# Products of two constant tables between the routing stage's real ones on TensorE

**Trace summary.** One profiled execution on the slowest core, in us unless ns is written; L12 is line 12 of the kernel. 1 busy time (PEld: TensorE's weight loads), 2 busy tenths in 40 slices (PEclk: granted clock), 3 DMA queues, 4 the chain that ended last, 5 costly groups with the idle time before them and its releaser, 6 DMA issues. The chain is left out here.

```text
span 1417.0 us, 19527 instructions
## 1 busy us (share of the span) xinstructions
PE 1305.9 (92%) x7151; PEld 1128.9 (80%) x7151; DVE 834.1 (59%) x1784; ACT 600.5 (42%) x909; POOL 449.2 (32%) x344
## 2 busy tenths in 40 slices
PE   4999989999999999999998799899999737999996
PEld 3788777778888888888887799788888626989985
DVE  4775488766665454465535223676777466676662
ACT  2433355556665554463432323433233222555562
POOL 1000265645654566575432112021121101121121
PEclk9999999999999999999999899999999955999998
DMA  7443467777886766777633664432322115789893
GB/s 196 178 149 129 152 209 199 196 205 234 230 238 197 212 186 190 192 242 178 193 114 127 210 205 140 140 119 82 132 84 98 54 62 192 211 258 257 237 273 58
DMA packets 85008, 246.45 MB, mean 174 GB/s; under 512 B 16716, under 2 KB 31403, under 8 KB 84925
## 3 DMA queue, kind: packets, MB, share of 16 engines
q1 hardware_dynamic: 46588, 138.31, 30.2%
q0 software_dynamic: 20912, 69.79, 21.0%
q10 hardware_dynamic: 17424, 37.25, 7.1%
HBM read 181.38 MB, written 63.93 MB: 173 GB/s over the span
## 5 line engine op out<-in xcount | busy, mean ns | idle before, releaser
L2342 PE MATMUL acc<-W,xh_all 128*128 128x512 f32 x640 | 255.0, 398 | 0.0
L2343 PE MATMUL acc<-W,xh_all 128*128 128x512 f32 x640 | 250.2, 391 | 0.0
L757 POOL DMA_INDIRECT W<-h_d,edge_cols x170 | 169.6, 998 | 175.2 <-PE mB L2242 132.0
L2345 PE MATMUL acc<-W,xl_all 128*128 128x512 f32 x640 | 197.9, 391 | 0.0
L1091 DVE SCALAR_TENSOR_TENSOR W<-W,edge_cols 128x500 fp32r<-128x500 f32 x170 | 114.2, 735 | 109.7 <-ACT W L1842 109.6
L746 POOL TENSOR_TENSOR xl_all<-raw,xh_all 128x1024 fp32r<-128x1024 f32 x40 | 96.1, 2402 | 215.7 <-ACT xh_all L1778 215.0
L1842 ACT ACTIVATE W<-W,edge_cols 128x500 fp32r<-128x500 f32 x170 | 106.5, 703 | 120.2 <-PE mB L2242 115.3
L2345 PEld LDWEIGHTS acc<-W,xl_all 128*128 128x128 f32 x640 | 120.4, 188 | 26.0
L2342 PEld LDWEIGHTS acc<-W,xh_all 128*128 128x128 f32 x640 | 120.5, 188 | 24.2 <-issue 0.5
L2343 PEld LDWEIGHTS acc<-W,xh_all 128*128 128x128 f32 x640 | 120.7, 189 | 23.8
L2587 PE MATMUL acc<-xh_all,W 128*128 128x256 f32 x256 | 74.8, 292 | 2.4 <-DVE xl_all L1617 2.4
(11 more groups left out here) (425 smaller groups left out, 3317.1 us busy)
## 6 DMA issues: line engine op xcount, KB each, us to landing
wraw<-in_L_ffn_w_dram SPq DMA_DIRECT2D x32, 512.0 KB
raw<-xT_d SPq DMA_DIRECT2D x30, 512.0 KB, 5.0
za<-in_L_ffn_w_dram SPq DMA_DIRECT2D x16, 512.0 KB
zn<-in_L_ffn_w_dram SPq DMA_DIRECT2D x16, 512.0 KB
xT_d<-ot ACTq DMA_DIRECT2D x10, 512.0 KB, 2.6
qT_d<-ot ACTq DMA_DIRECT2D x10, 512.0 KB, 5.3
kT_d<-ot ACTq DMA_DIRECT2D x10, 512.0 KB, 4.2
raw<-kT_d SPq DMA_DIRECT2D x10, 512.0 KB, 4.7
```

The costliest lines, as they stand in the source:

```text
L757: nc.gpsimd.indirect_dma_start(rows_at(v, k).bitcast(F32), None, h2_d[:, :], bass.IndirectOffsetOnAxis(ap=src_t[:, c:c + 1].bitcast(U32), ...
L2342: pe.matmul(to, xh[u][:, xk], slot_hi(s, 512 * h, 512 * h + 512), start=k == 0, stop=False)
L2343: pe.matmul(to, xh[u][:, xk], slot_lo(s, 512 * h, 512 * h + 512), start=False, stop=False)
L2345: last = pe.matmul(to, xl[u][:, xk], slot_hi(s, 512 * h, 512 * h + 512), start=False, stop=k == KD - 1)
```

**Starting point.**

- median of 3 runs: 1418.71 us (1417.29 to 1419.86)
- profiled execution: 1418.71 us, span 1417.0 us
- TensorE busy in the span: 1305.9 us (92%)
- VectorE, ScalarE, GpSimd busy: 834.1, 600.5, 449.2 us
- granted clock, mean of the span: 0.958
- slices (of 35.4 us) with TensorE's clock at 0.5: the 33rd and 34th of 40, about 1134 to 1204 us
- the eight turns L2400 of the last tile; eight turns L2547 of the scores; each group of eight token turns L2577: 1.97 us each group at the low clock; 1.07 us for L2577 at 1209.00 us
- starts of L2587 to L2589, first 25 products: 0.21 us apart from 1193.15 to 1198.06 us; 0.12 apart after that
- first expert product starts: 1192.77 us
- one-hot tables of one expert on VectorE (L1593, ten of them): 2.71 us
- waits of TensorE after the first expert product until the end of its work: none in the list of waits

**Computes.**

```python
xn = layernorm(x)
x = x + gnn(xn, edges, ...) + mix(xn, ...)
xf = layernorm(x)
scores = softmax(xf @ router_w + router_b)         # 1250 x 8
G, idx = top_k(scores.T, 256)                      # each of 8 experts takes its 256 best tokens
toks = xf[idx]                                     # 8 x 256 x 1024
h1 = relu(einsum("ekh,ehf->ekf", toks, w1) + b1)   # 1024 -> 512
eo = einsum("ekf,efh->ekh", h1, w2) + b2           # 512 -> 1024
out = x + zeros_like(xf).at[idx].add(eo * G)
```

**Change tried.** Function `keep_clock(n)` is added. It issues n products of `ident` (the 128 x 128 identity, stationary) and `ones` (128 x 128, moving), both plain fp32, into the first 128 columns of PSUM tile `acc[0]`; nobody reads the result, and the experts' first products start these columns anew. It is called at six places: 18 products before the last tile's turns (behind a wait for the last attention output, which VectorE reads from `acc[0]`), 4 before and 9 behind its logits, 8 in each of the eight rounds (`NB` is 8), 8 behind the first two lists, and 8 behind each of the two turns of the first expert's tokens: 119 in all.

```diff
--- before.py
+++ after.py
@@ -2532,13 +2532,21 @@
                         last.then_inc(fq_sum, 1)
                     between(i, n)
 
+            def keep_clock(n):
+                for m in range(n):
+                    pe.matmul(acc[0][:, 0:P], ident[:, :], ones[:, :], start=True, stop=True)
+
             for i in range(NQ):
                 fq_pair(i)
             pe.wait_ge(w_split, UH + KD * NP + KE)
             pe.wait_ge(side_copied, KD + T)
             final_turns(pe, fin_step)
+            pe.wait_ge(o_ready, T)
+            keep_clock(18)
             turn_xf(T - 1)
+            keep_clock(4)
             route_logits(T - 1)
+            keep_clock(9)
 
 
             pe.wait_ge(rt_dve, RT_WIDE)
@@ -2550,6 +2558,7 @@
             pe.wait_ge(g_lo, T)
             pe.wait_ge(tri_ready, 3)
             for b in range(NB):
+                keep_clock(8)
                 pe.wait_ge(rt_dve, RT_REACHED[b])
                 pe.matmul(mB[:, 0:1], blk, reached[:, b:b + 1], start=True, stop=True).then_inc(rt_pe, 1)
             pe.wait_ge(rt_dve, RT_LIMIT)
```

**Outcome.** Run time went down by 0.56%.

| | before | with the change |
|---|---|---|
| median of 6 runs | 1418.58 us (1417.29 to 1419.86) | 1411.05 us (1406.31 to 1414.19) |
| ratio | | 0.9944, 95% interval 0.9923 to 0.9964 |
| profiled execution | 1418.71 us, span 1417.0 | 1414.19 us, span 1412.6 |
| mean granted clock of the span | 0.958 | 0.973 |

The kernel became 7.5 us faster. The profiled execution is the slowest of the six. Over these six, the time tends to fall as the mean granted clock rises: 1414.19, 1413.10 and 1412.08 us at 0.973 to 0.974, 1410.01 at 0.975, 1407.97 at 0.979, 1406.31 at 0.981.

A forecast was written before the change was run, and what follows sets the result against it. Routing was taken to be bound by waits for VectorE or ScalarE, with TensorE's small products at half clock; gains from last turns through first expert products, less filler overhang, summed to about 10 us, giving 1409 us, range 1403.5 to 1415.5.

The forecast's parts named there:

- The price of a filler: Routing stage on TensorE: one 128-column filler costs about 0.64 us at half clock and an estimated 0.32 at full.
- the 0.6 us of overhang: Before the last tile's turns: eighteen fillers take 5.8 us in a gap of 5.4; 0.6 us is subtracted from the gain.
- the eight rounds gained: Threshold search: eight fillers and the round's product take 2.8 us against a period of 2.88, gaining only some 0.7 us.
- the prediction's terms: Up to the lists: last turns and logits 0.9 + 1.7 less 0.6, wide turns 0.95, rounds 0.7, marks 0.9 us.
- If the clock holds: Whole chain from the last turns to the first expert products: about 10 us gained if the clock stays at 2.4 GHz.
- the prediction's rival: Fillers do not hold the clock, cost 0.64 us each; rounds lose over 20 us, kernel near 1450; slower given 0.08.
- a gain of some 3.5: First list to first expert product: about 1.7 us from the lists reaches the first gather, and token turns gain 1.8.
- The experts' stage after it has no wait: Experts' stage: no wait on TensorE, so nearly all the gain reaches the end, less perhaps one microsecond if weights come late.
- the 2.3 us won in the first products: Start of the experts' stage: the first 25 expert products gain 0.09 us each, 2.3 us.
- the lists and the token turns: Before the experts: two lists at 2.7 us instead of 4.42, about 1.7 reaching the first gather; token turns gain 1.8.

**Why the prediction was right, and which of its steps failed.**

**The main cause: TensorE's clock.** The prediction said that the fillers pay by keeping the clock at 2.4 GHz while the routing stage waits for VectorE, so that the real products there take half the time. That is what happened. From 1150 to 1160 us the granted clock went from 0.50 to 1.00; before, TensorE had been idle for 5.4 us in a row ahead of the stage, and busy 1.76 us in 10 within it. The same eight turns took 1.09 us instead of 1.97, the same logits 1.95 instead of 3.58, a round's product 0.38 instead of 0.59. From the last feed-forward product to the first list the time fell from 48.1 to 42.0 us, and with only the 95 fillers ahead of the lists kept it was 43.2, and 48.1 with only the 24 behind them. Those two kernels took 1415.76 and 1417.08 us, 2.5 and 1.2 us under before, which is less together than the 7.5 of the whole; why stays open. The kernel took 1411.05 us instead of 1418.58, against a forecast of 1409 in a range of 1403.5 to 1415.5. The Trainium skill, "TensorE: Matmul & The Clock Gate", section "What's actually happening", says that the low rate is the default and that activity releases it; the trace agrees, 0.50 without fillers and 1.00 with them in the rounds.

**The price of a filler was too high by a third.** The prediction put it at 0.32 us at full clock, taken between rows of 8 and of 161 columns at the low clock. It measured 0.24 (eighteen in 4.26 us), close to the 0.23 of an eight-column product, and 0.44 at half clock, where 0.64 was predicted and eight columns take 0.45. From 8 to 128 columns the number hardly mattered; I had scaled it. So the 0.6 us of overhang did not come (the last tile's turns began at 7.42 us, 7.45 before), and the eight rounds gained 1.4 us instead of 0.7, with 0.4 us of waiting still left in most rounds. Up to the lists the gain was 6.1 us, where the prediction's terms make 4.6.

**"If the clock holds" failed at the lists.** The prediction let the two lists run at full clock, 2.7 us each. They took 4.42 and 4.43 us, as before. Between the last round and the first list there were three gaps without fillers, of 0.7, 0.6 and 2.0 us, and the clock fell at about 1165 us, within the last of them, so that it was 0.50 when the lists began. With those gaps filled as well the first list took 2.75 us, and the clock fell behind it: the second took 4.43, only 1.7 us were gained up to the first expert product, and the kernel took 1410.7 us. So it was not the gaps alone. That the list blocks themselves let the clock fall fits these rows, and those of the experts' stage below, but it was not tested for the first two lists, which stayed in one block in every kernel.

**Fillers at the low clock cost time, as the prediction's rival said, in one place.** The rival was that fillers at half clock do not fit into their gaps and hold the real work up, at 0.64 us each. The eight fillers behind the lists ran at half clock and took 3.55 us, 0.44 each, up to the first token turn. Before, that turn had waited 2.1 us for its data; counted from the second list the turn came 1.3 us later than before. The turns and the split after it won 0.9 us back. From the first list to the first expert product the change lost 0.4 us where the prediction expected a gain of some 3.5.

**"The experts' stage after it has no wait" was true and not enough.** That stage has no waits, but it has low clock: behind some of the six blocks of 2.29 us of four-column list products, the granted clock is 0.50 for about 3.4 us, and the expert takes 28.2 us instead of 26.7. The profiled execution after had three such stretches, that of before one. The two more took 3.0 us and hid the 2.3 us won in the first products. With the lists spread between other products there was none, the stage took 207.3 us instead of 211.9, and the kernel 1407.5 us, in runs within 3.3 us of each other instead of 7.9. By the medians the stretches are mostly no cost of the change: spread in the kernel before, without fillers, the lists brought 2.6 us too (1415.42 us), against 3.6 with the fillers, and the fillers were worth 7.6 us there and 7.5 here. The difference of 1 us may be the change's own; the runs do not settle it.

**That the number came so close is in part luck.** The gain was 7.5 us against a forecast of 9.7. In the profiled executions two errors of opposite sign stand behind this: the lists and the token turns, which ran wholly or in part at the low clock, gave 3.9 us less than forecast, and the stretch up to the lists 1.5 more. The experts' stage lost 0.6 us there where 2.3 were forecast, so that those two executions lie only 4.5 us apart; that of the change was the slowest of its six, and how much this stage loses in the others has no trace.

**Which block is hit differs from execution to execution.** Of the six, the first, fourth and sixth were hit with the change, the fourth alone before it; with the fillers behind the lists removed, the first, third and fifth were, and the clock also fell once in the middle of nine fillers, which then took 3.03 us instead of 2.25. The Trainium skill, "TensorE: Matmul & The Clock Gate", section "What's actually happening", says that the monitor behind the clock gate runs free of the program, so that one kernel spends a different number of products at the low clock from run to run. The six runs of the change fit it, one kernel with a mean clock from 0.981 (1406.31 us) to 0.973 (1414.19 us). How the low stretches were spread over the executions that have no trace stays open.

**What to carry to other kernels.**

Where a routing or reduction stage leaves TensorE idle between small products, read the granted clock of the stage beside its waits: here 119 products of constants in those gaps brought 0.56%, where the fillers fitted into the gaps and the clock was still full when they began. Start such fillers before the clock has fallen, and check whether those that start at the low clock still fit their gap (eight took 3.55 us instead of 2, and held the next product up by 1.3). Here the eight were still not a loss on the whole: with them and the sixteen behind them taken out the kernel took 1415.76 us instead of 1411.05. Look also for blocks of very small products in a stage that seems fully busy; spreading them among large ones brought 2.6 us without any filler, and 3.6 with them (the latter within overlapping intervals).

**What the runs showed of the hardware that was not expected.**

- A plain fp32 product of 128 x 128 by 128 columns took 0.24 us at full clock and 0.44 at half; one with 8 columns took 0.23 and 0.45.
- A block of twenty four-column products, 2.29 us long and without a gap before or behind it, was followed by 3.4 us of expert products at granted clock 0.50 behind 10 of 30 such blocks in five executions, on an engine that the profile shows busy throughout. Spread among products of 256 columns, the same small products were followed by no low stretch in two executions.
- The low clock's pace for 256 columns was 0.213 us, the full clock's 0.120, each product with a weight load of its own. The Trainium skill, "TensorE: Matmul & The Clock Gate", section "Wait — 56ns, not 53.3ns?", gives columns divided by 1.2 GHz for the low clock, 0.213, and the trace agrees; for the full clock it gives columns divided by 2.4 GHz and 2.5 ns more, which makes an estimate of 0.109 us, and here the measured 0.120 decides.
